# Four stages on one core: a recurrence's output product in 64x64 tiles, and the order of a feed-forward's scales

**Trace summary.** The page is one execution under the profiler, slowest core; times in us unless marked ns, Lnnn a source line. Parts: engine busy times, 40 slices in busy tenths (PEclk is TensorE's granted clock), DMA queues, the critical chain, the costliest instruction groups (busy, mean ns, idle before and its releaser), DMA issues. The chain is left out here.

```text
span 2405.0 us, 86970 instructions
## 1 busy us (share of the span) xinstructions
PE 2294.1 (95%) x34816; PEld 1559.1 (65%) x34816; DVE 1652.6 (69%) x4605; ACT 1066.8 (44%) x2707; POOL 1236.3 (51%) x1674
## 2 busy tenths in 40 slices
PE   7999999999999999869999999988999999997997
PEld 3566666656666666446666666657777777775775
DVE  3788888888877777458888888872444444443997
ACT  2655556655566666422222222222444444443444
POOL 3555555555555555337777777762443333341333
PEclk8999999999999999989999999997999999998999
DMA  3211111111111111020000000000100010001222
GB/s 98 87 50 63 58 63 63 63 63 63 63 63 63 63 61 56 32 65 27 31 31 31 29 27 31 31 20 24 31 31 31 31 34 31 31 28 46 80 88 78
DMA packets 101618, 117.59 MB, mean 49 GB/s; under 512 B 10672, under 2 KB 80080, under 8 KB 101456
## 3 DMA queue, kind: packets, MB, share of 16 engines
q1 hardware_dynamic: 101456, 115.44, 14.5%
HBM read 48.29 MB, written 33.55 MB: 34 GB/s over the span
## 5 line engine op out<-in xcount | busy, mean ns | idle before, releaser
L1447 ACT ACTIVATE r_state<-ps_state 128x64 f32<-128x64 f32 x1024 | 228.7, 223 | 336.3 <-PE ps_state L1544 330.6
L1541 PE MATMUL ps_state<-r_state,later_pairs_a 64*64 64x32 f32 x8192 | 340.9, 221 | 18.5 <-ACT r_state L1447 12.7
L1541 PEld LDWEIGHTS ps_state<-r_state,later_pairs_a 64*64 64x64 f32 x8192 | 287.7, 135 | 99.8 <-issue 81.4
L1544 PE MATMUL ps_state<-r_state,later_pairs_a 64*64 64x32 f32 x8192 | 341.1, 222 | 0.0
L423 DVE CUSTOM_DVE_ANT_0 ps_near<-ps_near,mask 128x512 f32<-128x512 f32 (+1 forms) x512 | 270.2, 588 | 92.0 <-PE ps_near L519 91.9
L295 POOL TENSOR_SCALAR_AFFINE_SELECT probsT<-probsT 128x512 f32<-128x512 f32 x256 | 159.3, 634 | 278.6 <-ACT probsT L406 169.1
L1544 PEld LDWEIGHTS ps_state<-r_state,later_pairs_a 64*64 64x64 f32 x8192 | 285.1, 135 | 0.0
L423 DVE CUSTOM_DVE_ANT_0 ps_far<-ps_far,mask 128x384 f32<-128x384 f32 (+1 forms) x512 | 198.3, 457 | 31.3 <-PE ps_far L519 30.3
L1254 PE MATMUL ps_down<-kept_w_downT,f_hT 128*128 128x256 f32 (+1 forms) x768 | 190.6, 390 | 1.9 <-ACT f_hT L1166 1.9
L1161 ACT ACTIVATE f_silu<-ps_gate 128x704 f32<-128x704 f32 x64 | 48.5, 757 | 313.8 <-PE ps_gate L1246 310.3
L527 PE MATMUL ps_far<-Q,K 32*128 32x256 f32 (+2 forms) x1536 | 178.7, 414 | 1.0 <-ACT probsT L403 0.5
(11 more groups left out here) (208 smaller groups left out, 5512.5 us busy)
## 6 DMA issues: line engine op xcount, KB each, us to landing
q_swap<-q_sin SPq DMA_DIRECT2D x128, 128.0 KB, 2.1
k_swap<-k_sin SPq DMA_DIRECT2D x128, 128.0 KB, 2.1
xT<-in_xT_dram SPq DMA_DIRECT2D x16, 512.0 KB, 3.7
xtok<-in_x_dram SPq DMA_DIRECT2D x16, 512.0 KB, 3.9
x_rows<-x SPq DMA_DIRECT2D x16, 512.0 KB, 2.9
f_x<-x_rows SPq DMA_DIRECT2D x64, 128.0 KB, 2.0
x_rows<-f_x SPq DMA_DIRECT2D x64, 128.0 KB, 1.7
r_x<-x_rows SPq DMA_DIRECT2D x64, 128.0 KB, 2.0
```

What stands on the lines that cost most here:

```text
L1447: nc.scalar.activation(state[:, j % 2, banks, :, t, 0, :], sums[:, j % 2, banks, :, now], ACT.Tanh).then_inc(state_ready[t], 1)
L1541: nc.tensor.matmul(sums[half(v), j % 2, stays, c, now], A[half(v), 3 * q, c, :], last[half(v), stays, c, :], start=False, stop=True, skip_ ...
L1544: out = nc.tensor.matmul(sums[half(1 - v), j % 2, changes, c, now], A[half(v), 3 * q + 1 + was, c, :], last[half(v), changes, c, :], start ...
```

**Starting point.**

| What | Value |
|---|---|
| time, median of three runs | 2406.42 us (2405.65 to 2412.16) |
| the profiled execution | 2406.75 us, its span 2405.0 us |
| busy: PE, DVE, POOL, ACT | 2294.1, 1652.6, 1236.3, 1066.8 us |
| 0 to 1040 us, about attention | PE 994.53, DVE 778.53, ACT 590.51, POOL 553.14 us |
| 1040 to 1620 us, about the feed-forward | PE 569.03, DVE 474.85, POOL 400.64, ACT 159.22 us |
| 1620 to 2250 us, about the recurrence | PE 589.38, DVE 263.92, ACT 247.34, POOL 225.06 us |
| 2250 to 2405 us, about the channel mix | PE 141.21, DVE 135.34, ACT 69.73, POOL 57.51 us |

**Task.**

```python
x = layernorm(x + attention(x))     # 16 heads, latent size 32, rope, causal softmax, then y @ cproj_w.T
x = layernorm(x + fp4_ffn(x))       # xq = quant(x); h = silu(xq @ gate.T) * (xq @ up.T); quant(h) @ down.T, 704 hidden
x = layernorm(x + recurrence(x))    # state = tanh(state @ tanh(a) + x_t @ b); outs = state @ c + skip * x_t
                                    # over 512 steps, then x + outs @ w_out.T + b_out
x = layernorm(x + channel_mix(x))   # sigmoid(xr @ W_r.T) * (relu(xk @ W_k.T)**2 @ W_v.T)

def quant(x):                       # blocks of 16 along the last axis
    scale = max(max(abs(block)) / 6, 1e-12)
    return nearest_of(0, .5, 1, 1.5, 2, 3, 4, 6)(abs(block / scale)) * sign(block) * scale
```

**Change tried.** In the recurrence the output product is made of four products of 64x64 tiles for each half of the channels: two halves of the tokens, two halves of the rows; the two halves of the rows go to two banks, which DVE adds in two steps, and the transposes move to another bank. In attention the output product and one of the two key projections are made in tiles of 128x32. In the feed-forward the short chunk is filled with zeros up to 128 rows, and the block maxima and scales of x are made before the rounding, apart from those of h; POOL waits for each by itself.

```diff
 def out_projection(bank, half):                              # attention
-    out = nc.tensor.matmul(bank[:, n * DIM:(n + 1) * DIM], yfT[:, c, q * P:(q + 1) * P], wc_t[:, c, :],
-                           start=(c == 0), stop=(c == CC - 1))
+    for t in range(GROUP):
+        out = nc.tensor.matmul(bank[rows_of(t), n * DIM:(n + 1) * DIM], yfT[:, c, q * P + t * LATENT:q * P + (t + 1) * LATENT],
+                               wc_t[:, c, :], start=(c == 0), stop=(c == CC - 1), skip_group_check=True)
...
+def project_keys(bank):
+    for c in range(CC):
+        for t in range(GROUP):
+            at = DIM + t * LATENT
+            out = nc.tensor.matmul(bank[rows_of(t), :], w_qk16[:, c, at:at + LATENT], xT[:, c, :],
+                                   start=(c == 0), stop=(c == CC - 1), skip_group_check=True)
+    out.then_inc(k16_full, 1)
...
-                        project(near[1], DIM, 0, k16_full)
+                        project_keys(near[1])
...
                         nc.gpsimd.tensor_tensor(blocks(ratio[:, n, 0:DIM]), ...)   # feed-forward, POOL
                     if exists(i, 0):
+                        pool.wait_ge(recip_ready, scales(i, i))
...
+def make_scales(i, n, first, last, done):                    # feed-forward, DVE
+    some = slice(first, last)
+    nc.vector.tensor_scalar(over[:, n, some], amax[:, n, some], OVER_SIXTH, FP4_MIN_SCALE, ALU.mult, ALU.max).then_inc(over_ready, 1)
+    dve.wait_ge(over_ready, done)
+    if later(i, -1, FIRST):
+        dve.wait_ge(fp4_ready, i - FIRST)
+    nc.vector.reciprocal(recip[:, n, some], over[:, n, some]).then_inc(recip_ready, 1)
+    nc.vector.tensor_scalar(scale[:, n, some], amax[:, n, some], 1.0 / FP4_MAX, FP4_MIN_SCALE, ALU.mult, ALU.max).then_inc(scale_ready, 1)
...
                         nc.vector.bn_aggr(mv[:, n, :], stats[:, n, :]).then_inc(mv_ready, 1)
+                    if exists(i, 3):
+                        dve.wait_ge(x_loaded[(j + 3) % UNROLL], 16 * k + 16 * ((j + 3) // UNROLL + 1))
+                        nc.vector.tensor_reduce(amax[:, n, 0:XB], blocks(x[:, (j + 3) % UNROLL, :]), AX.X, ALU.max,
+                                                apply_absolute_value=True).then_inc(x_amax, 1)
+                        dve.wait_ge(x_amax, i + 4)
+                        make_scales(i, n, 0, XB, scales(i, i - 1))
                     if rounds(i):
...
-                    if exists(i, 3):
-                        ...   (the same maxima of x, behind the rounding)
...
+                    if exists(i, 0):
+                        dve.wait_ge(h_amax, i + 1)
+                        make_scales(i, n, XB, BLOCKS, scales(i, i))
...
+nc.vector.memset(w_downT[FFN % P:P, KD - 1, :], 0.0)
+nc.vector.memset(hT[FFN % P:P, :, KD - 1, :], 0.0).then_inc(set_up, 1)
...
-                        m = min(P, FFN - kd * P)
-                        out = nc.tensor.matmul(ps_down[:, 0:DIM], hT[0:m, j % 2, kd, :], w_downT[0:m, kd, :],
+                        out = nc.tensor.matmul(ps_down[:, 0:DIM], hT[:, j % 2, kd, :], w_downT[:, kd, :],
...
-    TURN, MIX, OUT = 0, (1, 3), 2                            # recurrence
+    TURN, MIX, OUT = 1, (1, 3), (2, 0)
...
-                        nc.vector.tensor_tensor(z[:, s, :], room[:, s, OUT, :], x_twice[:, s, :], ALU.add).then_inc(z_added, 1)
+                        nc.vector.tensor_tensor(z[:, s, :], room[:, s, OUT[0], :], x_twice[:, s, :], ALU.add).then_inc(z_half, 1)
+                        dve.wait_ge(z_half, i)
+                        nc.vector.tensor_tensor(z[:, s, :], room[:, s, OUT[1], :], z[:, s, :], ALU.add).then_inc(z_added, 1)
...
-                    out = nc.tensor.matmul(room[:, s, OUT, :], outs[:, s, c, :], w_outT[:, c, :], start=(c == 0), stop=(c == CC - 1))
+                    for tokens in range(2):
+                        for r in range(2):
+                            out = nc.tensor.matmul(room[half(tokens), s, OUT[r], :], outs[half(r), s, c, half(tokens)], w_outT[half(r), c, :],
+                                                   start=(c == 0), stop=(c == CC - 1), skip_group_check=True)
```

More of the change, by code:

```diff
@@ L1083, in rounds, with scales @@
             return exists(i, 2) or exists(i, -1)
+        def scales(x_step, h_step):
+            if not isinstance(x_step, int):
+                return x_step + h_step + 5
+            return min(max(x_step + 4, 0), TILES) + min(max(h_step + 1, 0), TILES)
         def parts(t, i, w):
@@ L1118, in _ @@
                 nc.gpsimd.memset(exponent[:], -0.5).then_inc(set_up, 1)
-                pool.wait_ge(set_up, 1)
+                pool.wait_ge(set_up, 2)
                 def step(i, j, k):
@@ L1134, in step @@
                         pool.wait_ge(rounded_ready, i + (1 - FIRST))
-                        pool.wait_ge(scale_ready, i + (1 - FIRST))
+                        pool.wait_ge(scale_ready, scales(i - 1, i - 1))
                         if exists(i, -1) and later(i, -1, 2):
@@ L1141, in step @@
                                                 spread(parts(scale[:, s, :], i, 1)), ALU.mult).then_inc(fp4_ready, 1)
-                    if exists(i, 3) or exists(i, 0):
-                        pool.wait_ge(recip_ready, i + (2 - FIRST))
+                    if exists(i, 3):
+                        pool.wait_ge(recip_ready, scales(i, i - 1))
                         if later(i, -1, FIRST):
                             pool.wait_ge(shifted, i - FIRST)
-                    if exists(i, 3):
                         nc.gpsimd.tensor_tensor(blocks(ratio[:, n, 0:DIM]), blocks(x[:, (j + 3) % UNROLL, :]),
@@ L1149, in step @@
                     if exists(i, 0):
+                        pool.wait_ge(recip_ready, scales(i, i))
+                        if not exists(i, 3):
+                            pool.wait_ge(shifted, i - FIRST)
                         nc.gpsimd.tensor_tensor(blocks(ratio[:, n, DIM:]), blocks(h[:, s, :]),
@@ L1207, in step @@
                         nc.vector.scalar_tensor_tensor(q, p, -ROUNDER, q, ALU.mult, ALU.add).then_inc(rounded_ready, 1)
[L1209 to L1212, removed]
                     if exists(i, 0):
@@ L1240, in _ @@
                 pe.wait_ge(kept.loaded, 16)
+                pe.wait_ge(set_up, 2)
                 def up(j, ps, at):
@@ L1357, in recurrence @@
         twice_half, twice_ready = sem("twice_half"), sem("twice_ready")
-        z_added, mv_ready = sem("z_added"), sem("mv_ready")
+        z_half, z_added, mv_ready = sem("z_half"), sem("z_added"), sem("mv_ready")
         veps_ready, rstd_ready, x3_ready = sem("veps_ready"), sem("rstd_ready"), sem("x3_ready")
@@ L1611, in step @@
                                 if before:
-                                    fill(j, OUT, 40, True)
+                                    fill(j, OUT[0], 40, True)
                                 await_count(xn_ready, next_tile)
@@ L1621, in step @@
                                 if before:
-                                    fill(j, OUT, 9, c == 0)
+                                    fill(j, OUT[0], 9, c == 0)
                                 if c == 0:
```

**After the run.** Change in run time: -3.6%.

The changed kernel took 2320.56 us (median of four runs, 2320.15 to 2321.36) against 2406.03 us for the kernel before on the same chip: a ratio of 0.964, 95% interval 0.9624 to 0.9657, or 85.5 us less. The profiled execution took 2320.48 us, its span 2318.7 us.

What follows compares the result with a forecast made beforehand. The prediction took PE to bound attention and the recurrence, and a loop of DVE and POOL the feed-forward, with PE almost as full. Gains of 20 + 25 + 5 = 50 us gave 2356 us, range 2328 to 2386 us.

Steps and rivals of the forecast that it cites:

- the two large terms of the sum: The recurrence's 20 us and the feed-forward's 25 us, out of a forecast gain of 50 us.
- The recurrence, forecast 20 us: Recurrence: half of each output product's 0.37 us falls away, 0.18 us at 128 places, 23 us, reduced to 20 us.
- DVE's second addition, for which 3 us were taken off: Recurrence: a little deducted for DVE's second addition, taking the gain from 23 us to 20 us.
- The feed-forward, forecast 25 us: Feed-forward: shorter DVE and POOL loop and filled chunk save 0.4 us in each of 64 tiles, 25 us.
- Attention, forecast 5 us: Attention: one shape change fewer, 0.1 us each, in 32 output products and 16 key projections, 5 us.
- The rival: Recurrence: only two of four 64x64 tiles run together, 0.43 us more at 128 places, 2431 us; slower was given 0.04.

**Why the prediction was right in kind and too small in size.**

**Outright: 81 of the 86 us by which the two traced executions differ come from changes of the tile shape on TensorE that fell away, and from a loop between VectorE and GpSimd that was shortened.** With the recurrence's output product put back into the full array, the kernel took 2359.4 us, 38.9 us more than the changed kernel's 2320.6 us. With the scales of x put back behind the rounding it took 2364.6 us, 44.1 us more. With the short chunk of 64 rows put back it took 2346.8 us, 26.2 us more; this last part is worth something only when the scales are early. The direction, the stages and the limiting engines were forecast rightly; the two large terms of the sum were mis-sized, 45 us forecast together and 81 us measured, and the time fell outside the range.

**The recurrence, forecast 20 us, measured 39 to 41.** The step that failed is the estimate that of the 0.37 us that an output product added to its step, half is streaming that stays, and half is the change of shape. In 64x64 tiles only 0.03 to 0.04 us stayed: a step with the product takes 0.89 to 0.90 us, a step with state products alone 0.86 us, so 0.33 us fell away, 128 x 0.33 = 42 us. What the forecast left out is the time that TensorE waits for tanh in every step. The trace of the kernel before had it to see, in a step with state products alone:

```profile
1900.82 0.23 PE L1544 MATMUL ps_state<-r_state,later_pairs_a 64*64 64x32 f32 x2
1901.25 0.25 PE L1541 MATMUL ps_state<-r_state,later_pairs_a 64*64 64x32 f32 x2 [0.20 <-ACT r_state L1447]
```

From the last state product to the next one that is 0.43 us. With the output product in 64x64 tiles it is 0.50 us, so all but 0.07 us of it fits into the wait; in the full array it is 0.78 us, and 0.35 us stand out. DVE's second addition, for which 3 us were taken off, was not measured by itself; the 42 us of the steps against the 40.6 us of the stage leave little room for it.

That it is the shape, and not the size or the mere presence of a product, was shown so: in two tiles of 128x64 the output product cost almost as much as in the full array (steps of 1.18 us against 1.22 to 1.23 us). One 128x128 product of 16 columns, which streams next to nothing, put in front of the 64x64 product that already fills the wait, cost 0.25 us a step and 15.4 us in all. The same tiny product in a 64x64 tile left the time as it was (2320.6 us). The three that cost took 128 rows between products of 64; in the feed-forward it was 64 rows between products of 128 that cost, so it is the difference and not the rows. Of the 0.33 us, 0.25 us is thus shown as the change of shape alone; the other 0.08 us, in which the full-array product differs from the tiny one, was not taken apart. The Trainium skill, "TensorEngine Tiling (Array Packing)", section "Tiling Modes", says that changing the tiling mode drains TensorE, while another tile of the same mode does not. The trace agrees: behind the start of a state product, a product of another shape starts after 0.15 or 0.16 us, one of the same shape after 0.04 us.

**The feed-forward, forecast 25 us, measured 40.5.** The loop was read rightly: maxima out of it, POOL's ratio of x moved into POOL's wait. The step that failed is the size: that three more small instructions on DVE would leave 0.5 us of the 1.0, and that a tile would get 0.4 us shorter in all. It got 0.63 us shorter. DVE's busy time rose from 250.43 us in 34 tiles to 283.89 us in 36.6, that is 7.37 to 7.76 us a tile, 0.39 us, while its wait for POOL fell from 1.06 us to none: the loop could gain 0.67 us. The filled chunk was taken to be worth most of the 0.33 us that a load was seen to wait. It is worth 0.39 us: 0.28 us up to the start of the next product, and 0.11 us in the length of that product. A tile went from 8.83 us, held by the loop, to 8.59 us with the early scales, held by TensorE, and to 8.20 us with the filled chunk as well. By the early scales alone, with the short chunk put back, the feed-forward went from 541.6 to 524.4 us; by the filled chunk alone it did not move (542.4 us); by both it went to 501.1 us. Neither part's worth can be read by adding: the first limit hides the second.

**Attention, forecast 5 us, about 1 us seen and not resolved.** In one cycle the products of values and the output product lose 0.12 and 0.09 us, and the cycle 0.19 us (14.82 to 14.63). Of the 63 distances between cycles 23 shrink so, by 0.16 to 0.21 us. But two cycles became longer, from 15.6 to 16.4 us and from 16.4 to between 17.7 and 18.1 us, in all seven traced executions with the new attention, and some later ones grew by 0.13 us (15.10 to 15.23). From the products of values of the first cycle to those of the 59th, the seven take 876.8 to 877.7 us, against 878.1 us in the one traced execution before. The rest of the stage varies more than that: its last store came at 1031.6 us before, and between 1027.5 and 1034.5 us after. Why those cycles are longer stays open.

**The rival** that the four small tiles run two at a time and stream twice as long did not happen: from the first of them to the next state product it takes 0.46 us, where it took 0.63 us from the product in the full array.

**What to carry to other kernels.**

Look on TensorE's timeline for places where the tile shape differs from that of the neighbours, even for one short product or one short last chunk: here four such excursions cost 0.25 to 0.39 us there and back, and filling a short chunk with zeros or cutting a full product into the neighbours' tiles removed that. Before pricing a product, by its streaming or by its shape, ask whether the engine would have waited in that time anyway: the recurrence's transposes still go through the full array between 64x64 tiles, and their step takes only 0.11 us more than an empty one (0.97 against 0.86 us), the way there and back included. Where two engines' loops are nearly equal, test the parts alone: the one that isn't the limit is worth nothing until the other is gone.

**What the hardware showed that was not expected.**

A product of 16 columns that changes the tile shape costs 0.25 us, while the whole output product in the matching shape, 256 columns in four tiles, costs 0.03 to 0.04 us, since the rest of it lies in a wait for tanh. The price falls on both sides: 0.15 to 0.16 us instead of 0.04 us on the way in, and on the way out 0.63 us (full array) or 0.58 us (128x64) instead of 0.46 us to the next state product. In the feed-forward a part of it, 0.11 us, shows only in the length of the product behind the one that changed the shape.
